# Two tile passes of a graph network run four stages deep, and its second one-hot targets move to ScalarE

## What was changed

Both passes get a generator `deep` that holds four tiles in a step: TensorE takes up a tile's softmax weights (slice pass) or its router product (token pass) one step later than before, and the normalised tile has four buffers instead of two in the slice pass. The slice pass is unrolled instead of looped on all engines but SyncE. Routing goes in batches of 5 tiles (10 batches, the last of 4) with the parts spread over four steps, the scatters run eight tiles behind, and the ring of normalised tokens holds 20 tiles instead of 21. The one-hot targets of the second gather are built by ScalarE as relu(1 - (d - iota)^2), in four squares and one relu per group, into the same four buffers.

```diff
-RB = 7
-NBT = NT // RB
-XR = 3 * RB
+RB = 5
+NBT = -(-NT // RB)
+XR = 4 * RB
...
+        off_sq = [ar.take(GRP * P).rearrange("p (j n) -> p j n", j=GRP) for _ in range(2)]
...
-        a_xn = [ar.take(C + 1) for _ in range(2)]
+        a_xn = [ar.take(C + 1) for _ in range(4)]
...
+        def deep():
+
+            none = (None, None, None)
+            for u in range(NT + 3):
+                yield [(u - k, (u - k) % 2, (u - k) // 2) if 0 <= u - k < NT else none for k in range(4)]
...
             # GpSimd, token pass
-            for _, (t, s, n), (t_, s_, n_) in stepped():
+            for _, (t, s, n), _, (td, sd, nd) in deep():
                 if t is not None:
                     pool.wait_ge(*upto("c_var", t + 1))
                     pool.tensor_tensor(c_rstd[s], c_veps[s], mhalf[:, 0:1], ALU.pow).then_inc(sem("c_rstd"), 1)
-                if t_ is not None and t_ >= RB + 5:
-                    scatter(t_ - RB - 5)
-            for t in range(NT - RB - 5, NT):
+                if td is not None and td >= RB + 3:
+                    scatter(td - RB - 3)
+            for t in range(NT - RB - 3, NT):
                 scatter(t)
...
             # ScalarE, second gather
+            def targets1(g, h):
+
+                sq = off_sq[h % 2]
+                if due(g - 1):
+                    act.wait_ge(*upto("g1_oh", g - 1))
+                for j in range(GRP):
+                    act.activation(sq[:, j, :], iota[:, :], ACT.Square, scale=-1.0, bias=span(dl_t, g * GRP + j, 1)).then_inc(sem("g1_sq"), 1)
+                act.wait_ge(*upto("g1_sq", GRP * (g + 1)))
+                if due(g - 3):
+                    act.wait_ge(*upto("g1_sum_mm", g - 3))
+                act.activation(oh[h], sq, ACT.Relu, scale=-1.0, bias=ones[:, 0:1]).then_inc(sem("g1_oh"), 1)
...
                 for h in range(BPB):
+                    targets1(i * BPB + h + 2, (h + 2) % BPB)
...
             # VectorE, slice pass
-            for (t, s, n), (tb, sb_, nb), (t_, s_, n_) in staged(dve):
+            for (t, s, n), (tb, sb_, nb), (t_, s_, n_), _ in deep():
+                if tb is not None:
+                    dve.wait_ge(*upto("f1_rstd", tb + 1))
+                    if due(tb - 3):
+                        dve.wait_ge(*upto("f1_t", tb - 3))
+                        dve.wait_ge(*upto("f1_u_mm", tb - 3))
+                    dve.tensor_scalar(a_xn[tb % 4][:, 0:C], acc[:, tb, :], a_mv[sb_][:, 0:1], a_rstd[sb_], ALU.subtract, ALU.mult).then_inc(sem("f1_xn"), 1)
                 if t_ is not None:
...
-                if tb is not None:
-                    dve.wait_ge(*upto("f1_rstd", tb + 1))
-                    if due(tb - 1):
-                        dve.wait_ge(*upto("f1_t", tb - 1))
-                        dve.wait_ge(*upto("f1_u_mm", tb - 1))
...
             # VectorE, second gather
-            def targets1(g, h):
-                if due(g - 3):
-                    dve.wait_ge(*upto("g1_sum_mm", g - 3))
-                one_hots(oh[h], P, dl_t, g).then_inc(sem("g1_oh"), 1)
...
             # VectorE, token pass
-                if t_ is not None:
-                    dve.wait_ge(*upto("c_r_mm", t_ + 1))
-                    dve.tensor_copy(at(logits, t_), bank[3][:, 0:8]).then_inc(sem("c_r"), 1)
-                    if t_ >= RB:
-                        for part in ((0,), (1, 2), (3, 4), (5,), (6,), (), ())[t_ % RB]:
-                            route(t_ // RB - 1, part)
-            for part in range(RB):
+                if td is not None:
+                    dve.wait_ge(*upto("c_r_mm", td + 1))
+                    dve.tensor_copy(at(logits, td), bank[3][:, 0:8]).then_inc(sem("c_r"), 1)
+                    for b_ in range(NBT):
+                        after = td - min(RB * b_ + RB, NT) + 1
+                        for part in ((0,), (1, 2, 3), (4, 5), (6,))[after] if 0 <= after < 4 else ():
+                            route(b_, part)
+            for part in range(1, 7):
                 route(NBT - 1, part)
...
             # TensorE, slice pass
-            for _, (t, s, n), (t_, s_, n_) in staged(pe):
+            for _, (t, s, n), _, (t_, s_, n_) in deep():
+                if t_ is not None:
+                    pe.wait_ge(*upto("f1_sw", t_ + 1))
+                    if due(t_):
+                        pe.wait_ge(*upto("f1_swt", t_))
+                    for j in range(4):
+                        last = pe.transpose(bank[3][:, P * j:P * j + P], a_sw[s_][:, P * j:P * j + P], ident[:, :])
+                    last.then_inc(sem("f1_swt_mm"), 1)
                 if t is not None:
...
+                if t_ is not None:
+                    r = rows_of(t_)
+                    for j in range(4):
+                        last = mm(bank[4 + j][:, 0:257], a_sw[s_][0:r, P * j:P * j + P], a_xn[t_ % 4][0:r, :],
+                                  start=t_ == 0, stop=is_last(t_), skip_group_check=True)
+                    last.then_inc(sem("f1_u_mm"), 1)
```

More of the change, by code:

```diff
@@ L430, in build @@
         seen_f = ar.take(8)
-        ra = [ar.take(RB * 8).rearrange("p (t e) -> p t e", e=8) for _ in range(3)]
-        rb = [ar.take(RB) for _ in range(6)]
+        r_all = [ar.take(RB * 8).rearrange("p (t e) -> p t e", e=8) for _ in range(3)]
+        r_each = [ar.take(RB) for _ in range(6)]
         desc8 = ar.take(8)
@@ L870, in _ @@
                 pool.memset(v, 0.0).then_inc(sem("bd_zeroed"), 1)
-            for s in range(2):
+            for s in range(4):
                 pool.memset(a_xn[s][:, C:C + 1], 1.0).then_inc(sem("a_ones"), 1)
-            for t, s, n in node_tiles(pool):
+            for t in range(NT):
+                s = t % 2
                 pool.wait_ge(*upto("f1_var", t + 1))
-                alone(pool)
                 pool.tensor_tensor(a_rstd[s], a_veps[s], mhalf[:, 0:1], ALU.pow).then_inc(sem("f1_rstd"), 1)
@@ L897, in scatter @@
                         out=xs_d[:, :], out_offset=bass.IndirectOffsetOnAxis(ap=pos[0:r, t, k:k + 1], axis=0),
-                        in_=x4[t % XR][0:r, :], in_offset=None).then_inc(sem(f"x4_out{t // RB % 3}"), 16)
-            for _, (t, s, n), (t_, s_, n_) in stepped():
+                        in_=x4[t % XR][0:r, :], in_offset=None).then_inc(sem(f"x4_out{t // RB % 4}"), 16)
+            for _, (t, s, n), _, (td, sd, nd) in deep():
                 if t is not None:
@@ L903, in _ @@
                     pool.tensor_tensor(c_rstd[s], c_veps[s], mhalf[:, 0:1], ALU.pow).then_inc(sem("c_rstd"), 1)
-                if t_ is not None and t_ >= RB + 5:
-                    scatter(t_ - RB - 5)
-            for t in range(NT - RB - 5, NT):
+                if td is not None and td >= RB + 3:
+                    scatter(td - RB - 3)
+            for t in range(NT - RB - 3, NT):
                 scatter(t)
-            for j in range(3):
-                pool.wait_ge(*upto(f"x4_out{j}", 16 * 2 * RB * len(range(j, NBT, 3))))
+            for j in range(4):
+                pool.wait_ge(*upto(f"x4_out{j}", 16 * 2 * sum(min(RB, NT - RB * b_) for b_ in range(j, NBT, 4))))
             if phase_end(pool):
@@ L1033, in _ @@
                 return
[L1035 to L1040, removed]
+            for _, (tb, sb_, nb), (t_, s_, n_), (td, sd, nd) in deep():
+                if td is not None:
+                    act.wait_ge(*upto("f1_swt_mm", td + 1))
+                    if due(td - 1):
+                        act.wait_ge(*upto(f"f1_swt_out{sd}", 16 * nd))
+                    act.activation(a_swt[sd], bank[3][:, :], ACT.Copy).then_inc(sem("f1_swt"), 1)
+                if tb is not None:
+                    act.wait_ge(*upto("f1_t", tb + 1))
+                    if due(tb - 1):
+                        act.wait_ge(*upto("f1_l_mm", tb - 1))
+                    act.activation(a_xnt[sb_], bank[0][:, 0:C], ACT.Copy).then_inc(sem("f1_xnt"), 1)
                 if t_ is not None:
@@ L1045, in _ @@
                     act.activation(a_ex[s_], a_lg[s_], ACT.Exp).then_inc(sem("f1_ex"), 1)
[L1046 to L1052, removed]
+                if td is not None:
+                    act.wait_ge(*upto("f1_swt", td + 1))
+                    act.dma_start(tile(swt_d, td), a_swt[sd]).then_inc(sem(f"f1_swt_out{sd}"), 16)
             for s in range(2):
@@ L1083, in _ @@
                 return
+            def targets1(g, h):
[8 more added lines that the diff above has]
+                act.activation(oh[h], sq, ACT.Relu, scale=-1.0, bias=ones[:, 0:1]).then_inc(sem("g1_oh"), 1)
             act.dma_start(k_xnt, tile(xnt3_d, 0)).then_inc(sem("kv_in"), 16)
+            targets1(0, 0)
+            targets1(1, 1)
             for i, m1, m2 in gather_bodies(act):
                 for h in range(BPB):
+                    targets1(i * BPB + h + 2, (h + 2) % BPB)
                     if m1 is not None and h == 0:
@@ L1115, in _ @@
                 return
-            for (t, s, n), _, (t_, s_, n_) in stepped():
+            for (t, s, n), _, (t_, s_, n_), (td, sd, nd) in deep():
```

(87 more changed lines are left out.)

## What the kernel has to compute

```python
xn = _layernorm(x)
x = x + _L0_gnn_ref(xn, ..., edge_index, edge_type_8) + _L0_mix_ref(xn[None], ...)[0]
x = x + _L0_ffn_ref(_layernorm(x)[None], ...)[0]
xn = _layernorm(x)
x = x + _L1_gnn_ref(xn, src, dst, ...) + _L1_mix_ref(xn[None], ...)[0]
x = x + _L1_ffn_ref(_layernorm(x)[None], ...)[0]

# in _L0_ffn_ref
slice_weights = jax.nn.softmax((x_mid @ W_slice + b_slice) / temp, axis=-1)
slice_norm = slice_weights.sum(axis=2)
slice_token = jnp.einsum('bhnc,bhng->bhgc', fx_mid, slice_weights)
# in _L1_gnn_ref
summed = jax.ops.segment_sum(feat[src], dst, num_segments=n)
# in _moe
probs = jax.nn.softmax(logits, axis=-1)
rw, re = jax.lax.top_k(probs, TOP_K)
out = out + combine[:, e:e + 1] * y
```

## Baseline

| | before |
|---|---|
| time, median of three | 5,775.29 us |
| profiled execution: time, span | 5,788.08 us, 5,786.4 us |
| TensorE busy | 4,094.0 us (71%) |
| VectorE busy | 2,891.5 us (50%) |
| ScalarE busy | 731.5 us (13%) |
| GpSimd busy | 3,445.6 us (60%) |
| share of the chain that ended last: GpSimd gathers, line 667 | 43% |

### One profiled run, no edit

How to read it: one execution, slowest core, us unless ns; L and a number is a source line. 1 busy time by engine, 2 the same in 40 slices (tenths; PEclk the granted TensorE clock), 3 DMA queues, 4 the chain that set the end, 5 groups by cost and what they waited for, 6 DMA issues and landing times.

```text
span 5786.4 us, 91330 instructions
## 1 busy us (share of the span) xinstructions
PE 4094.0 (71%) x18466; PEld 2917.2 (50%) x18469; DVE 2891.5 (50%) x8771; ACT 731.5 (13%) x1512; POOL 3445.6 (60%) x3700
## 2 busy tenths in 40 slices
PE   4999677777777777766888667777666666664590
PEld 3555455566555555553456444545444444443580
DVE  6888555555656566656754333333322222236333
ACT  0222111111100000001223000110000000002350
POOL 0111577777777777770002777777777777756326
PEclk8999888988989999978989999899878888775795
DMA  2333444444555555541124333333333333331334
GB/s 84 127 127 132 131 138 139 142 139 143 144 154 161 159 157 163 157 133 63 63 78 155 109 109 109 110 111 111 110 110 110 110 109 110 104 117 62 102 118 138
DMA packets 389679, 701.56 MB, mean 121 GB/s; under 512 B 96061, under 2 KB 259741, under 8 KB 382629
## 3 DMA queue, kind: packets, MB, share of 16 engines
q0 software_dynamic: 165360, 449.59, 26.4%
q10 hardware_dynamic: 135244, 125.67, 7.3%
q1 hardware_dynamic: 89000, 125.45, 6.5%
HBM read 571.07 MB, written 127.70 MB: 121 GB/s over the span
## 4 chain that ended last, share of the span: by engine, by line
POOL 44%; issue 24%; PE 20%; DVE 5%; DMA 4%; ACT 1%; POOLq 1%; SPq 1%; ACTq 0%; DVEq 0%
POOL arena L667 43%; PE bank L1973 6%; DMA arena<-y_table,arena 2%; PE bank L1889 2%; PE bank L2334 2%; PE bank L2199 2%; PE bank L2343 2%; PE bank L2148 1%; PE bank L1956 1%; POOL arena L926 1%; PE bank L1988 1%; PE bank L2311 1%; PE bank L2211 1%; DVE arena L1577 1%; DVE arena L1570 1%
## 5 line engine op out<-in xcount | busy, mean ns | idle before, releaser
L2007 PE MATMUL bank<-arena 128*128 x7040 | 2074.7, 448 | 1123.6 <-SPq L506 925.3
L2007 PEld LDWEIGHTS bank<-arena 128*128 128x128 f32 x7040 | 1499.6, 222 | 1577.2 <-issue 1351.3
L667 POOL DMA_INDIRECT arena<-z_table,arena x1564 | 1526.7, 976 | 493.0 <-issue 474.4
L667 POOL DMA_INDIRECT arena<-y_table,arena x1564 | 1497.4, 957 | 486.2 <-issue 463.7
L1389 DVE TENSOR_TENSOR acc<-acc,bank 128x256 f32 x880 | 367.0, 417 | 1030.7 <-PE bank L2007 1024.5
L1313 DVE TENSOR_TENSOR arena<-iota,dl_t 128x512 bf16<-128x512 f32 (+1 forms) x883 | 606.6, 687 | 133.8 <-issue 98.7
L1433 DVE TENSOR_SCALAR arena<-iota,dl_t,arena 128x128 f32<-128x128 f32 x1764 | 501.1, 361 | 61.0 <-DVE arena L1428 33.1
L1973 PE MATMUL bank<-arena 128*128 128x512 f32 x784 | 354.7, 606 | 7.9 <-issue 7.7
L855 POOL TENSOR_TENSOR arena<-arena,mhalf 128x1 f32<-128x1 f32 x49 | 50.2, 1025 | 509.6 <-DVE arena L1309 509.6
L1404 DVE TENSOR_SCALAR arena<-arena,node_at 128x512 bf16<-128x512 uint16 x443 | 167.7, 378 | 299.0 <-DMA arena<-dst_rows 288.1
L1889 PE MATMUL bank<-ident,arena 128*128 128x128 f32 x700 | 156.5, 309 | 183.8 <-DVE arena L1804 77.1
(11 more groups left out here) (389 smaller groups left out, 4933.3 us busy)
## 6 DMA issues: line engine op xcount, KB each, us to landing
arena<-dst_rows ACTq DMA_DIRECT2D x444, 128.0 KB
y_table<-arena SPq DMA_DIRECT2D x49, 1024.0 KB, 4.3
arena<-xn_t ACTq DMA_DIRECT2D x196, 128.0 KB
arena<-y_table,arena POOLq DMA_INDIRECT x1564
arena<-z_table,arena POOLq DMA_INDIRECT x1564
arena<-xn_by_expert SPq DMA_DIRECT2D x105, 128.0 KB, 2.1
y_by_expert<-arena POOLq DMA_DIRECT2D x105, 128.0 KB, 2.0
xn_t<-arena ACTq DMA_DIRECT2D x98, 128.0 KB, 2.5
```

The source lines that it names most:

```text
L667: pool.indirect_dma_start(out=ring[:, at_:at_ + C], out_offset=None, in_=table, in_offset=bass.IndirectOffsetOnAxis(ap=idx_s[:, k:k + 1], ...
L2007: last = mm(bank[h % 2][:, 0:C], lhs[:, j, :], rows_, start=j == 0, stop=j == GRP - 1)
```

## On the chip

New time over old: 0.9748, so faster.

The changed kernel takes 5,628.34 us (median of four runs, 5,628.25 to 5,632.24) against 5,775.6 us: ratio 0.9748, 95% interval 0.9731 to 0.9765, 147 us less. The forecast was 5,689 us, with 5,660 to 5,730 us as its range; the direction was right, the size too small by 61 us.

The account below looks back on a forecast made before the run. It took TensorE to bound the slice pass, GpSimd's gathers the second gather, GpSimd's roots and scatters the token pass. Savings of 46 + 28 + 12 = 86 us off 5,775.3 us gave 5,689 us, range 5,660 to 5,730.

Parts of the forecast that it names:

- All three expected gains: Whole kernel: slice pass 46 us, second gather 28 us, token pass 12 us saved, 86 us in sum.
- the floor: Slice pass: TensorE's busy 5.1 us per tile taken as needed, so 5.2 to 5.3 us per tile, about 46 us saved.
- The moved targets: Second gather: one-hot builds moved from VectorE to ScalarE shorten gathers; at most 37 us, 28 us counted.
- the steady period: Token pass: about 3.85 us per tile hardly moves, as GpSimd's root and two scatters take 3.09 us without routing.
- The tail behind the last root: Token pass, end: three tiles' scatters, 2.5 us each, leave the tail; part of the 12 us saved.
- The strongest way to the other side: Second gather: late ScalarE targets stall GpSimd 0.3 us per group; slice pass gains only 20 us; about 5,780 us; slower 0.03.

## Afterwards

### Why the direction was right and the size wrong

The change removed 147 us (5,775.6 to 5,628.3 us), where 86 us had been forecast. All three expected gains came, and each was larger than its term: 46, 28 and 12 us were forecast; the slice pass alone gave 75.7 us in a timed run, the moved targets about 49 us by a run in which VectorE built them a second time (5,688.0 us), and the remaining 22 us are left for the token pass (27.8 us by the two traces; it was not timed alone).

**Main cause: in the slice pass the engines no longer wait for one another in a ring.** Before, a tile took 6.2 us, and VectorE's normalisation waited 1.2 us per tile until TensorE had finished the products of the tile before last, since it had two buffers. The waits of the kernel before, 2,700 to 2,900 us, show it (total us, times, longest):

```profile
DVE arena L1561 <- PE bank L2148: 38.4, 32, 1.2
```

With the change, VectorE has 0.3 us of waits in 33 tiles and is busy 92.6% of the time, and a tile takes 4.62 us: (6.19 - 4.62) x 49 = 77 us. With that pass changed alone the kernel took 5,710.0 us, against 5,785.7 us for the kernel before on that chip. With four buffers and VectorE's new order but the old three stages on TensorE and ScalarE a tile took 5.28 us; with the loops merely unrolled it took 6.12 us and the kernel no less time than before. So the buffers and VectorE's order bring 0.84 us per tile, the fourth stage on top of them 0.66 us, the unrolling nothing that the time shows.

**The step that failed there: the floor.** The prediction took TensorE's busy time, 82.5 of 100 us, as work that a tile needs, 5.1 us, and set 5.2 to 5.3 us per tile; VectorE, it said, still fits. But TensorE's busy time was no floor: with the same 19 matmuls per tile, at the same granted clock of 1.00, a tile now takes 4.62 us in all. The records of matmuls, whose ends the profile models, overlap: after the change those of one tile add up to 1.98 + 1.90 + 0.60 + 0.38 + 0.39 = 5.25 us. One group starts at 2,749.33 us with 1.98 us, to 2,751.31 us, and the next begins at 2,751.15 us. The engine that limits the pass is VectorE, whose ten instructions take 4.28 us per tile now and took 4.40 us before. By VectorE's busy time the forecast would have been (6.2 - 4.4) x 49 = 88 us at most, and 77 us came. The Trainium skill says on the page "Trainium Kernel Development and Optimization", section "Performance Expectations", that the busy time of matmuls "is a bad metric for how close a kernel is to roofline, because matmuls are pipelined". The trace agrees, with TensorE shown busy for 100.0 of 100 us while its weight load still waited 0.6 us per tile for VectorE.

**The moved targets: the mechanism was right, the size was off.** The prediction said that the gathers' instructions on GpSimd grow when VectorE's comparison of 128x512 runs beside them. That holds: their mean fell from 976 to 946 ns when ScalarE took the comparisons over, at 492 to 493 us of idle time between them in both kernels, and rose to 978 ns when VectorE made the same comparisons again into a buffer that nobody reads. 30 ns x 1,564 gathers = 47 us. The term counted only 28 us: it took a smaller excess (0.024 us, 37 us in all) and left a quarter of that to other work of VectorE. The trace of before could have settled it. The 155 gathers that began with 0.15 to 0.70 us of a comparison left hold 43.5 us of excess; the other 1,409 took 948 ns on average, among them those that began beside other work of VectorE. ScalarE, feared as late, needed 558.5 + 318.9 us of the stage's 1,954 us and delayed nothing: GpSimd's idle time is unchanged.

**The token pass: the steady period was wrong.** The prediction let it stay near 3.85 us per tile, since GpSimd's root and two scatters take 3.09 us in tiles without routing and routing five tiles costs VectorE as many instructions as routing seven; it let only the first tiles lose a wait of about 1 us for TensorE. Measured is 3.44 us, and every tile lost that wait. The waits of VectorE in the two kernels, 5,200 to 5,350 us before and 5,100 to 5,200 us after:

```profile
DVE arena L1816 <- PE bank L2311: 41.9, 39, 1.1
```

```profile
DVE arena L1823 <- POOL arena L910: 9.6, 12, 1.0
DVE arena L1781 <- ACT arena L1151: 2.6, 6, 0.4
```

Before, VectorE waited 1.1 us in each of 39 tiles for TensorE's router product; after, not at all, and instead it waits up to 1.0 us in some tiles for GpSimd's root, which now seldom waits for VectorE: its idle time ahead of the roots fell from 0.76 to 0.21 us per tile. That long and short steps even out because GpSimd may lag a little is an argument that fits these waits, and not shown by itself. With batches of seven again and the rest of the change kept, the steady tile took 3.47 us, so it is not the batch size; the fourth stage and the new order of the routing's parts were not tried apart. The tail behind the last root was sized well: three tiles' scatters, 7.5 us forecast, 36.2 - 28.0 = 8.2 us measured.

**The strongest way to the other side** did not come: the slice pass didn't stop at 20 us of gain, and TensorE's waits for targets did not stall the ring. Its sum was off, too: 391 stalls of 0.3 us are 117 us, which with 20 us of gain gives about 5,870 us and not 5,780 us.

### What to carry to other kernels

When a ring of engines is opened, look for the next limit in the busy time of the engines whose records do not overlap, and take the largest; TensorE's was too high a bound here, 5.1 us for a tile that came to take 4.62 us. Where GpSimd issues indirect DMAs without a stop, look for gathers that last longer than the median and what VectorE ran when they began; moving that instruction to ScalarE can pay even where VectorE limits nothing. Where a steady wait stands in every step of a pass, count it for every step and not for the first ones: one more stage took it away in all of them.

### What the runs showed of the hardware

A comparison on VectorE with both inputs in SBUF delays a gather that begins while it runs, until about its end, and no gather that is already under way. In the run that built the targets twice a gather began at 4,720.21 us, 0.60 us before a comparison's end, and took 1.42 us instead of 0.95; one that began at 4,710.01 us, 0.32 us before the end of another, took 1.14 us. The excess, 0.47 and 0.19 us, is the rest of the comparison less 0.13 us. For all 171 gathers of that run's second layer that began with 0.15 to 0.70 us of a comparison left it is the rest less 0.12 to 0.13 us; together they are 48 us longer. The 78 gathers during which a comparison began, with VectorE idle at their own start, took 947 ns on average. Those that began beside VectorE's sums with one operand in PSUM (106) or its reductions over 128x1024 (49) took 947 ns as well. ScalarE's squares and relus, 877 us in the same stage of the kernel after, left the mean at 946 ns.

The Trainium skill, page "SBUF — State Buffer", section "Who interferes with whom", says that a VectorE instruction with two SBUF inputs contends with a GpSimd instruction that reads SBUF, and that the order of issue decides which of them blocks. The run agrees where the gather comes second. It shows no block the other way round: 323 comparisons that began while a gather was under way took 687 ns on average, the other 116 took 694 ns.
